# First loads on two queues, products on a cleared tile, moved value copies and moved cross scores in a decoder layer

### What is the reference?

```python
x = layernorm(x + attn(x))                 # 32 heads of 16, 8 key/value heads, rotary, causal
x = layernorm(x + xattn(x, ctx, ctx))      # 32 heads of 128, 8 key/value heads
x = layernorm(x + ffn(x))                  # W = base + mean|w-base| * sign(w-base)

def xattn(q, k, v):
    Q = (q @ Wq.T).reshape(b, s, 8, 4, 128)
    K = (k @ Wk.T).reshape(b, s, 8, 128)
    V = (v @ Wv.T).reshape(b, s, 8, 128)
    p = softmax(where(causal, einsum('bqhed,bkhd->bheqk', Q, K) * 128 ** -0.5, min))
    return einsum('bheqk,bkhd->bqhed', p, V).reshape(b, s, 4096) @ Wd.T
```

### What does the change do?

The first weight slice comes in two halves on SyncE's queue, and the first context slice on ScalarE's queue (SyncE's loop starts with slice 1). TensorE runs five products on a tile that GpSimd has cleared, then the even value tiles of slice 0 (which need the first half alone), then the odd ones. On VectorE, four of the value copies stand between the low parts of `wqkv`, and the prepared output weights come later relative to the copies. In the cross stage the scores of two blocks later stand directly behind the transposes, except in blocks 2 and 6, where they need a query tile copied in the block before.

```diff
@@ -193,6 +193,8 @@
         wv_in = [sem(f"wv_in{i}") for i in range(2)]
         ctx_in = [sem(f"ctx_in{k}") for k in range(KT)]
         wv_h_ready, wv_l_ready = sem("wv_h_ready"), sem("wv_l_ready")
+        wv_half_in, wv_half_h, wv_half_l = sem("wv_half_in"), sem("wv_half_h"), sem("wv_half_l")
+        zero_ready = sem("zero_ready")
         ctx_h_ready, ctx_l_ready = sem("ctx_h_ready"), sem("ctx_l_ready")
         v_ready, v_copied = sem("v_ready"), sem("v_copied")
         v_out = [sem(f"v_out{i}") for i in range(4)]
@@ -261,7 +263,9 @@
 
         @block.sync
         def _(sp):
-            for k in range(KT):
+            sp.dma_start(wv_r[:, 0, 0:DM], wv_d[0][:, 0:DM]).then_inc(wv_half_in, 16)
+            sp.dma_start(wv_r[:, 0, DM:1024], wv_d[0][:, DM:1024]).then_inc(wv_in[0], 16)
+            for k in range(1, KT):
                 if k >= 2:
                     sp.wait_ge(wv_l_ready, k - 1)
                 sp.dma_start(wv_r[:, k % 2, :], wv_d[k]).then_inc(wv_in[k % 2], 16)
@@ -410,7 +414,21 @@
                     mm = value_part(t, k)
                 mm.then_inc(v_ready, 1)
 
-            for k in range(KT):
+            pe.wait_ge(zero_ready, 1)
+            for i in range(5):
+                pe.matmul(bank[7][:, 0:256], prob[:, 0, 0, :],
+                          prob[:, 0, 0:2, :], start=True, stop=True)
+            pe.wait_ge(ctx_h_ready, 1)
+            pe.wait_ge(ctx_l_ready, 1)
+            pe.wait_ge(wv_half_h, 1)
+            pe.wait_ge(wv_half_l, 1)
+            for t in range(0, 8, 2):
+                value_part(t, 0)
+            pe.wait_ge(wv_h_ready, 1)
+            pe.wait_ge(wv_l_ready, 1)
+            for t in range(1, 8, 2):
+                value_part(t, 0)
+            for k in range(1, KT):
                 pe.wait_ge(wv_h_ready, k + 1)
                 pe.wait_ge(wv_l_ready, k + 1)
                 pe.wait_ge(ctx_h_ready, k + 1)
@@ -676,9 +694,17 @@
                 mm.then_inc(cross_y, 1)
 
             def cross_iteration(g, first, last):
+                def next_scores(b):
+                    if b < 6:
+                        cross_scores(g, b + 2)
+                    elif not last:
+                        cross_scores(g + 1, b - 6)
+
                 for b in range(NB):
                     s = 8 * g + b
                     cross_turn(s, b)
+                    if b not in (2, 6):
+                        next_scores(b)
                     if last and b == 2:
                         pe.wait_ge(cototal_ready, 1)
                         pe.wait_ge(q_copied, 8 * NG)
@@ -689,10 +715,8 @@
                     elif not first:
                         cross_out(g - 1, 7)
                     cross_values(s, g, b)
-                    if b < 6:
-                        cross_scores(g, b + 2)
-                    elif not last:
-                        cross_scores(g + 1, b - 6)
+                    if b in (2, 6):
+                        next_scores(b)
                     if b < 2:
                         q_tile(g, 6 + b)
                     elif not last:
@@ -805,7 +829,13 @@
                 rows = slice(4 * h, 4 * h + 4)
                 act.activation(vg_h[:, rows, :], v_r[:, rows, :], ACT.Copy).then_inc(vg_h_ready, 1)
 
-            for k in range(KT):
+            act.dma_start(cT_r[:, 0, :], ctxT_d[0, :, 0, :]).then_inc(ctx_in[0], 16)
+            act.wait_ge(wv_half_in, 16)
+            act.activation(wv_h[:, 0, 0:DM], wv_r[:, 0, 0:DM], ACT.Copy).then_inc(wv_half_h, 1)
+            ctx_round(0, 0)
+            act.wait_ge(wv_in[0], 16)
+            act.activation(wv_h[:, 0, DM:1024], wv_r[:, 0, DM:1024], ACT.Copy).then_inc(wv_h_ready, 1)
+            for k in range(1, KT):
                 wv_round(k)
                 ctx_round(0, k)
             for k in range(KT):
@@ -1106,6 +1136,7 @@
                     if g == 6 and b + 2 < NB:
                         x_rest(b + 2)
 
+            pool.memset(prob[:, 0, 0:2, :], 0.0).then_inc(zero_ready, 1)
             x_round(0)
             x_rest(0)
             wk_round(0)
@@ -1208,7 +1239,14 @@
                 dve.tensor_tensor(vg_l[:, rows, :], v_r[:, rows, :], vg_h[:, rows, :].bitcast(F32), ALU.subtract)\
                    .then_inc(vg_ready, 1)
 
-            for k in range(KT):
+            dve.wait_ge(wv_half_h, 1)
+            dve.tensor_tensor(wv_l[:, 0, 0:DM], wv_r[:, 0, 0:DM], wv_h[:, 0, 0:DM].bitcast(F32), ALU.subtract)\
+               .then_inc(wv_half_l, 1)
+            ctx_rest(0, 0)
+            dve.wait_ge(wv_h_ready, 1)
+            dve.tensor_tensor(wv_l[:, 0, DM:1024], wv_r[:, 0, DM:1024], wv_h[:, 0, DM:1024].bitcast(F32),
+                              ALU.subtract).then_inc(wv_l_ready, 1)
+            for k in range(1, KT):
                 wv_rest(k)
                 ctx_rest(0, k)
             for k in range(KT):
@@ -1359,15 +1397,26 @@
                     if last and g in (5, 6):
                         v_rest(0, g - 5)
 
-            for k in range(KT):
+            def wqkv_rest(k):
                 dve.wait_ge(wqkv_h_ready, k + 1)
                 dve.tensor_tensor(wqkv_l[:, k, :], wqkv_r[:, k % 2, :], wqkv_h[:, k, :].bitcast(F32), ALU.subtract)\
                    .then_inc(wqkv_l_ready, 1)
-            for c in range(6):
-                value_out(2 * c)
-                value_out(2 * c + 1)
+
+            wqkv_rest(0)
+            wqkv_rest(1)
+            value_out(0)
+            value_out(1)
+            wqkv_rest(2)
+            value_out(2)
+            value_out(3)
+            wqkv_rest(3)
+            for c in range(4):
+                value_out(4 + 2 * c)
+                value_out(5 + 2 * c)
                 wo_rest(c)
+            wo_rest(4)
             value_out(12)
+            wo_rest(5)
             dve.wait_ge(consts_in, 16)
             rope_kv(0)
             rope_q(0)
```

### What did one profiled run look like?

The page is one execution under the profiler, slowest core; times in us unless marked ns, Lnnn a source line. Parts: engine busy times, 40 slices in busy tenths (PEclk is TensorE's granted clock), DMA queues, the critical chain, the costliest instruction groups (busy, mean ns, idle before and its releaser), DMA issues.

```text
span 1030.9 us, 17052 instructions
## 1 busy us (share of the span) xinstructions
PE 990.6 (96%) x4850; PEld 789.3 (77%) x4850; DVE 635.0 (62%) x2155; ACT 485.3 (47%) x1531; POOL 349.0 (34%) x324
## 2 busy tenths in 40 slices
PE   7999999999799999999999999999988999999996
PEld 5776666666478888888888888888866788888884
DVE  4666767767635455554645555464588776777645
ACT  4447767776734454544545454454554222222313
POOL 1034455554504333242433324243155220222002
PEclk9999999999999999999999999999999999999998
DMA  6840000001214232332423233242132332223002
GB/s 222 254 137 19 21 23 22 21 12 33 71 37 128 72 119 82 89 114 72 127 71 117 81 96 109 70 128 61 40 131 77 123 122 81 81 81 122 0 0 82
DMA packets 78962, 86.29 MB, mean 84 GB/s; under 512 B 4800, under 2 KB 56128, under 8 KB 78912
## 3 DMA queue, kind: packets, MB, share of 16 engines
q1 hardware_dynamic: 78912, 85.70, 26.5%
HBM read 79.39 MB, written 6.29 MB: 83 GB/s over the span
## 4 chain that ended last, share of the span: by engine, by line
PE 83%; DVE 5%; issue 5%; ACT 2%; POOL 2%; DMA 2%; SPq 0%; POOLq 0%; ACTq 0%; DVEq 0%
PE bank L395 22%; PE bank L397 22%; PE bank L396 22%; PE bank L642 5%; PE bank L533 3%; PE bank L652 2%; PE bank L541 2%; POOL prob L1034 2%; PE bank L569 1%; PE bank L567 1%; PE bank L554 1%; DVE prob L1271 1%; DMA wqkv_r<-wqkv_dram 1%; DMA wv_r<-wv_dram 1%; DVE stats L1570 1%
## 5 line engine op out<-in xcount | busy, mean ns | idle before, releaser
L1034 POOL TENSOR_TENSOR prob<-prob,rinv 128x512 f32<-128x512 f32 x128 | 134.1, 1048 | 246.8 <-DVE rinv L1279 246.8
L855 ACT ACTIVATE prob<-prob,nmax 128x128 f32<-128x128 f32 x512 | 198.8, 396 | 1.7 <-DVE nmax L1271 1.7
L1271 DVE CUSTOM_DVE_ANT_0 prob<-bank,consts 128x128 f32<-128x128 f32 x512 | 117.6, 285 | 36.2 <-issue 36.2
L832 ACT ACTIVATE qc<-bank 128x512 f32<-128x512 f32 x64 | 38.3, 599 | 167.1 <-PE bank L397 167.1
L1400 DVE TENSOR_TENSOR pT_l<-bank,pT_h 128x512 fp32r<-128x512 f32 x64 | 44.1, 690 | 116.5 <-ACT pT_h L932 116.5
L395 PE MATMUL bank<-xnT_h,wq_h 128*128 128x512 f32 x256 | 105.8, 413 | 2.1 <-ACT xnT_h L817 1.5
L395 PE MATMUL bank<-wd_h,aT_h 128*128 128x512 f32 x256 | 106.1, 414 | 1.0 <-DVE aT_l L1405 0.5
L397 PE MATMUL bank<-xnT_h,wq_l 128*128 128x512 f32 x256 | 100.5, 393 | 0.0
L397 PE MATMUL bank<-wd_h,aT_l 128*128 128x512 f32 x256 | 100.5, 393 | 0.0
L396 PE MATMUL bank<-xnT_l,wq_h 128*128 128x512 f32 x256 | 100.5, 393 | 0.0
L396 PE MATMUL bank<-wd_l,aT_h 128*128 128x512 f32 x256 | 100.1, 391 | 0.0
(11 more groups left out here) (139 smaller groups left out, 2273.0 us busy)
## 6 DMA issues: line engine op xcount, KB each, us to landing
cw<-fw_dram SPq DMA_DIRECT2D x56, 192.0 KB, 2.7
cm<-fm_dram SPq DMA_DIRECT2D x56, 192.0 KB, 2.7
fw<-fw_dram SPq DMA_DIRECT2D x21, 512.0 KB, 3.5
fm<-fm_dram SPq DMA_DIRECT2D x21, 512.0 KB, 4.3
wq_r<-wq_dram SPq DMA_DIRECT2D x32, 256.0 KB, 2.9
wd_r<-wd_dram SPq DMA_DIRECT2D x32, 256.0 KB, 3.3
v_scratch<-v_st SPq DMA_DIRECT2D x16, 256.0 KB, 3.4
v_r<-v_scratch SPq DMA_DIRECT2D x16, 256.0 KB, 2.8
```

The costliest lines, as they stand in the source:

```text
L832: act.activation(qc[:, e, bass.ts(h, 512)], bank[i][:, :], ACT.Copy).then_inc(q_copied, 1)
L855: a = act.activation(prob[:, i, e, :], prob[:, i, e, :], ACT.Exp, bias=nmax[:, i, e:e + 1], scale=-1.0, accum_out=rsum[:, i, e:e + 1])
L1034: pool.tensor_tensor(prob[:, i], prob[:, i], bcast(rinv[:, i, :], P, True), ALU.mult)\
L1271: m = dve.tensor_tensor_reduce(prob[:, i, e, :], score_bank[:, bass.ts(e, P)], cmask, -scale, 3.4e38, ALU.add, ALU.min, nmax[:, i, e:e + 1])
```

### What were the times without the change?

| | before |
|---|---|
| median of 3 runs | 1032.39 us (1030.86 to 1033.88) |
| profiled execution | 1032.74 us, span 1030.9 us |
| granted TensorE clock, mean | 0.993 |
| TensorE busy, whole span | 990.6 us (96%) |
| TensorE busy, 0 to 13 us | 5.42 us |
| TensorE busy, 13 to 60 us | 45.41 us |
| TensorE busy, 370 to 425 us (cross stage) | 55.00 us |
| TensorE busy, 480 to 790 us (cross stage) | 304.01 us |
| VectorE, ScalarE, GpSimd busy | 635.0, 485.3, 349.0 us |
| first rotary operation on VectorE starts | 49.04 us |
| chain that ended last | PE 83%, DVE 5%, issue 5%, ACT 2%, POOL 2%, DMA 2% |

### Faster or slower?

Slower: a run takes 0.8% more time than it did.

The change made the kernel slower. The changed kernel took 1040.68 us (median of 4 runs, 1039.18 to 1042.38) and the kernel before 1032.57 us; the ratio is 1.008 with a 95% interval of 1.0057 to 1.0104, so about 8.1 us were lost.

The account below looks back on a forecast made before the run. TensorE was taken to bound both places: busy without a gap in the cross stage, waiting for data at the start. 1032.4 - 3 (start, net) - 5.3 (cross stage) = 1024.1 us; predicted 1024.5 us, range 1019.5 to 1029.

Parts of the forecast that it names:

- The output-weight rounds on ScalarE and VectorE keep their pace: Start: the first rotary operation (49.04 us before) waits for these rounds, so about 2.3 of 5.3 us are lost, net 3.
- The copies between the low parts take away the wait of 1.6 us.: Start: value copies between the low parts remove the 1.6 us TensorE stood behind VectorE's copy.
- The halves over two queues land at about 4.1 us and real products start near 6.1 us.: Start: halves land about when the whole slice did (4.12 us); real products start near 6.1 us, 1.5 us earlier.
- The products on the cleared tile bring the real ones to full clock, 2.2 us.: Start: zero products from about 1.2 us let real ones start at or near full clock, saving 2.2 us (11 x 0.2).
- A TensorE that starts earlier ends the stage earlier.: Start: TensorE's earlier start (1.5 us) and fuller clock (2.2 us) counted as time saved, within 5.3 us, net 3.
- 48 turns between plain fp32 and fp32r products at 0.09 us give 4.3 us.: Cross stage: one of two slow turns (0.32 us, normally 0.23) goes in 6 of 8 blocks, 48 in all, 4.3 us.
- The strongest way to the other side, value products that come too late in the cross stage.: Cross stage: value product 0.8 us later delays copies, masks, splits; waits in twelve blocks take back 10 us, about 1034 us.

### Why was the prediction wrong?

The prediction said 1024.5 us (1019.5 to 1029), 0.8% faster; the kernel took 1040.68 us, 0.8% slower.

**The main cause is the new order of VectorE's value copies against the output-weight steps. It closes a loop through SyncE's program order.** SyncE issues the two stores of a pair of value copies behind an output-weight load, and that load waits for the output-weight step. The old order did that step ahead of the pair. The new one does it behind the following pair, whose copies wait, with four store buffers, for the landing of earlier stores: store landing 3.5 us, two copies 1.4 us, output-weight step 0.7 us, issue of load and store 0.4 to 0.5 us, 6.1 us per turn where it was 2.7. With this order alone the kernel before took 1041.42 us in place of 1033.41 (ratio 1.0071, 1.0054 to 1.0089). With the old order put back in the changed kernel the loss vanished (ratio 0.9997). With the new order kept and only SyncE's stores put ahead of the load, it took 1030.35 us (ratio 0.9967, 0.9953 to 0.9981).

A part of the loss comes with TensorE's clock. The loop makes TensorE stand for 3.6 us ahead of the transposes of the rotated queries, and from 67 to 70 us its granted clock is 0.50. From the end of that wait to the first exponential the changed kernel takes 8.7 us (66.96 to 75.67), and with the stores ahead of the load, where the wait is 0.9 us and the clock 1.00, 7.2 us (57.60 to 64.75). No run changes the clock alone.

Point by point:

- *"The output-weight rounds on ScalarE and VectorE keep their pace", with 2.3 us lost there.* This is the step that failed and turned the sign. The pace went from 2.7 to 6.1 us; the first rotary operation came at 62.67 us, not near 49. The prediction gave the 2.3 us without a working. It looked at VectorE's and ScalarE's order and read SyncE's order nowhere, although a load and two stores there stand in one line.
- *The copies between the low parts take away the wait of 1.6 us.* That wait is gone, but TensorE waited 4.9 us for the tenth copy instead. Freed of the loop, the new order is worth about 3 us (1030.35 against 1033.34 us with the old order, both with new start and moved scores); SyncE's order differs too between these two, and no run separates them. In the trace with the old order TensorE stood for 3.7 us ahead of the first value copy and its granted clock fell to 0.50 behind it; in the other it did neither.
- *The halves over two queues land at about 4.1 us and real products start near 6.1 us.* Missed: the first half was there at 6.64 us and the first product came at 8.70 us. With the same halves in one queue it was there at 3.44 us. The Trainium skill, page "DMA: Bandwidth & Descriptors", section "Queues, rings and completion order", says that each DMA engine takes turns between the queues that have work for it, packet by packet; the two runs agree in direction, since SyncE's first transfer then shares the engines with ScalarE's. Why as much as 3.2 us stays open: at the 350 GB/s that the changed kernel's trace shows from 5.5 to 7.5 us, the 256 KB of the other queue take 0.75 us, by estimate.
- *The products on the cleared tile bring the real ones to full clock, 2.2 us.* Missed: TensorE stood for 3.0 us behind them, and the granted clock was 0.50 (1.2 GHz) from 9 to 12 us; with the new start alone it stayed at 0.50 up to 13.5 us. They ended at 5.66 us by their number, and the data came later.
- *A TensorE that starts earlier ends the stage earlier.* The prediction's sum took this for granted, and the traces speak against it. With all first loads in one queue TensorE started at 7.59 us, as before, and reached full clock at 10.7 us in place of 12.8; then its wait for VectorE's first value copy grew from 1.6 to 3.2 us, and behind it the granted clock fell to 0.50 until 38 us; the stretch behind it took 1.6 us more than before. The first value copy sets the time here. It stands behind the low parts of `wqkv`: in the kernel before, with the new start alone and with it in one queue it starts 1.75 us after ScalarE's last `wqkv` copy does (31.03, 33.28 and 31.77 us). The new start alone cost 3 us (ratio 1.0029, 1.0017 to 1.0041), the one-queue form 2 us (1.0019, 1.0006 to 1.0032).
- *48 turns between plain fp32 and fp32r products at 0.09 us give 4.3 us.* One slow first product per block did go, but the new neighbours took its 0.09 us: scores behind transposes start 0.09 us later than an fp32r product did there, and a block took 7.50 us with the moved scores and 7.51 us before. The moved scores alone were 2 to 3 us faster (ratio 0.9971, 0.9959 to 0.9982), of which the trace shows 0.9 us in the first block.
- *The strongest way to the other side, value products that come too late in the cross stage.* It did not occur: in the changed kernel TensorE's wait for the low part of the probabilities fell from 5.1 to 3.6 us. The prediction gave a slower kernel a chance of 0.04, and it came from a place that was counted as a gain.

The parts add up: start +0.29%, scores -0.29%, copies +0.71%, in sum +0.71%, against +0.80% (0.57 to 1.04) for all three.

### What carries over to other kernels?

Before moving an operation on one engine, write down the whole ring it belongs to: who waits for its result, which transfer stands behind that waiter in the issuing engine's program order, and which buffer that transfer frees. A load that waits should not stand ahead of stores that free buffers. When a turn between two kinds of product is moved, price the new neighbour, not only the one that goes: here even plain fp32 scores behind plain fp32 transposes gave nothing back. And an engine that is made to start earlier only waits longer if something else sets the time; here its clock even fell behind the longer wait.

### What did the runs show that was not expected?

- TensorE's wait for VectorE's first value copy was followed by a granted clock of 1.00 where it was 1.6 us (the kernel before) and 2.3 us long (the new start alone), and by a fall to 0.50 where it was 3.2 us (all loads in one queue) and 3.7 us (the old copies put back). The stretch behind it took 13.7 us in the first two and 15.3 us in the other two. Each is one trace.
- A 256 KB load issued first on SyncE's queue landed at 3.44 us when all loads stood in that queue and at 6.6 us when ScalarE's queue carried one of them.
- A clock once raised was lost again without a wait: in the run with the old copies put back, the first real product at 8.61 us ran at full pace (0.23 us apart up to 9.85 us), then spacing rose to 0.43 us until 13.2 us, though TensorE was busy without a gap. In the kernel before, the recorded granted clock reads 1.00 from 7.5 to 12 us while the products were 0.427 us apart; in the changed kernel the same spacing stands beside a recorded 0.50, so the spacing is what this text goes by there.
- Four transposes are followed by an fp32r product after 0.35 us and by plain fp32 scores after 0.44 us.
